# Transposes of an int8-style feed-forward moved from TensorE to DMAs on SyncE's queue

### Which function is being tuned?

```python
def _weight_quant(w):
    scale = 1.0 / jnp.clip(jnp.mean(jnp.abs(w)), 1e-05)
    wq = jnp.clip(jnp.round(w * scale), -1.0, 1.0) / scale
    return w + jax.lax.stop_gradient(wq - w)

def _act_quant(x):
    scale = 127.0 / jnp.clip(jnp.max(jnp.abs(x), axis=-1, keepdims=True), 1e-05)
    xq = jnp.clip(jnp.round(x * scale), -128.0, 127.0) / scale
    return x + jax.lax.stop_gradient(xq - x)

def _bitlinear(x, w):
    return jnp.einsum('bsi,oi->bso', _act_quant(x), _weight_quant(w))
...
gate = jax.nn.silu(_bitlinear(x, w_gate))
up = _bitlinear(x, w_up)
return _bitlinear(gate * up, w_down)
...
x = x + jnp.tanh(g_xattn[0]) * _L0_xattn_ref(_layernorm(x, axis=-1), ctx_1024, ...)
x = x + jnp.tanh(g_ffn[0]) * _L0_ffn_ref(_layernorm(x, axis=-1), w_gate, w_up, w_down)
```

### What was edited?

Rounding now adds and subtracts one constant, so a rounded value is a whole float32. ScalarE writes it as bfloat16 to SBUF (`xq_whole`, `hq_whole`, `bit_whole`), and a DMA on SyncE's queue transposes it from SBUF to SBUF. The transposes on TensorE and the evictions after them go. `hqT` has two buffers. The transposed weights lie in blocks of 128 x 128, and the matmuls read them through strided views. SyncE's queue, in order, now holds these DMAs among loads and stores. The steps of every engine are reordered, PSUM banks are assigned anew, and the loads at the start come in another order.

```diff
+        xqT = sb("xqT", [P, NT, ND, P], BF16)
+        w_bit = sb("w_bit", [P, NH * D], BF16)
+        hqT = [w_bit[:, i * H:(i + 1) * H].rearrange("p (k n) -> p k n", n=P) for i in range(2)]
+        xq = sb("xq", [P, NT, D], BF16)
+        hq = [place_c[:, i * H // 2:(i + 1) * H // 2].bitcast(BF16) for i in range(2)]
...
+            def bit_rows(n):
+
+                sp.wait_ge(bit_ok, n + 1)
+                if n == 2:
+                    sp.wait_ge(wsum_ok, 3)
+                sp.dma_start_transpose((wgT, wuT, wdT)[n][:], w_bit[:]).then_inc(bitT_ok, 16)
+
+            def xq_rows(b, p):
+
+                wait(sp, xq_ok, b, p + 1)
+                wait(sp, g_ps, b, 2 * p - 2)
+                wait(sp, u_ps, b, 2 * p - 2)
+                sp.dma_start_transpose(xqT[:, 2 * p:2 * p + 2, :, :], half(xq, p)).then_inc(xqT_ok[p].sem, 16)
+
+            def hq_rows(b, t):
+
+                wait(sp, hq_ok, b, t + 1)
+                sp.wait_ge(bitT_ok, 48)
+                wait(sp, d_ps, b, t - 1)
+                sp.dma_start_transpose(hqT[t % 2], hq[t % 2]).then_inc(hqT_ok[t % 2].sem, 16)
...
+            fetch_ctx(0, 0)
+            fetch_x(0, 0)
+            fetch_x(0, 1)
+            fetch_ctx(0, 1)
+            fetch_wkv()
+            fetch_w1()
+            fetch_x_again(0)
+            fetch_gate()
             fetch_wqo()
...
             fetch_x_again(2)
+            xq_rows(1, 0)
             fetch_ctx(4, 0)
             fetch_ctx(4, 1)
+            xq_rows(1, 1)
             fetch_x(5, 0)
             fetch_x(5, 1)
+            hq_rows(1, 0)
+            hq_rows(1, 1)
+            hq_rows(1, 2)
             store(1, 0)
+            hq_rows(1, 3)
             store(1, 1)
...
-            def hq_columns(b, t):
-
-                wait(act, hqT_ps, b, t + 1)
-                wait(act, d_ps, b, t)
-                nc.scalar.activation(hqT[:], bank_h(b, "hqT", t).rearrange("p (k n) -> p k n", n=P), ACT.Identity,
-                                     bias=unlift_col, scale=LIFT_SCALE).then_inc(hqT_ok.sem, 1)
...
+            def hq_whole(b, t):
+
+                c, n = rounded_of(t)
+                wait(act, c, b, n)
+                act.wait_ge(bit_ok, 3)
+                wait(act, hqT_ok[t % 2], b, 16 * (t // 2))
+                nc.scalar.activation(hq[t % 2], prod[t % 2], ACT.Identity, bias=unlift_col).then_inc(hq_ok.sem, 1)
...
-            def hq_rows(b, t):
-                c, n = hq_of(t)
...
-                for k in range(NH):
-                    last = nc.tensor.transpose(bank_h(b, "hqT", t)[:, k * P:(k + 1) * P], hq_h[t % 2][:, k * P:(k + 1) * P], ident_h[:])
-                last.then_inc(hqT_ps.sem, 1)
-
             def down(b, t):
-                wait(pe, hqT_ok, b, t + 1)
-                pe.wait_ge(bitT_ok, 6)
+                wait(pe, hqT_ok[t % 2], b, 16 * (t // 2 + 1))
+                pe.wait_ge(bitT_ok, 48)
...
                 for k in range(NH):
-                    last = nc.tensor.matmul(bank(b, "down", t)[:, 0:D], hqT[:, k, :], wdT[:, k, :],
+                    last = nc.tensor.matmul(bank(b, "down", t)[:, 0:D].rearrange("p (k n) -> p k n", n=P), hqT[t % 2][:, k, :], wdT[:].rearrange("p (k j) n -> p k j n", k=ND)[:, :, k, :],
```

More of the change, by code:

```diff
@@ L216, in flamingo_layer, with rounded_of @@
         amaxq_ok = count("amaxq_ok", NT)
[L217 to L226, removed]
+        amax_ok, xs_ok, sgate_ok, sup_ok, xr_ok, xq_ok = (
+            count(n, 2) for n in ("amax_ok", "xs_ok", "sgate_ok", "sup_ok", "xr_ok", "xq_ok"))
+        g_ps, u_ps, sg_ok, prod_ok, hm_ok, hfac_ok, hout_ok, hq_ok, d_ps, out_ok = (
+            count(n, 4) for n in ("g_ps", "u_ps", "sg_ok", "prod_ok", "hm_ok", "hfac_ok", "hout_ok",
+                                  "hq_ok", "d_ps", "out_ok"))
+        xqT_ok = [count(f"xqT_ok{p}", 16) for p in range(2)]
+        hqT_ok = [count(f"hqT_ok{i}", 32) for i in range(2)]
+        hc_hr_ok = count("hc_hr_ok", 8)
+        hr_act, hr_pool = count("hr_act", 2), count("hr_pool", 2)
+        def rounded_of(t):
+            return (hr_act if t % 2 else hr_pool), t // 2 + 1
         last_reader = {"kv": (e_lo_ok, 1), "den": (y_lo_ok, 1), "num": (yn_ok, 1), "S": (s_lo_ok, 1), "o": (r1_ok, 1),
                        "embT": (embT_lo_ok, 1), "kT": (kmax_ok, 1), "q": (th_ok, 1), "mx": (bias_ok, 1),
-                       "n1T": (n1T_lo_ok, 1), "h": (h_lo_ok, 1), "f": (r2_ok, 1), "xqT": (xqT_ok, 1), "gate": (sg_ok, 1),
-                       "up": (prod_ok, 1), "hqT": (hqT_ok, 1), "down": (out_ok, 1)}
+                       "n1T": (n1T_lo_ok, 1), "h": (h_lo_ok, 1), "f": (r2_ok, 1), "gate": (sg_ok, 1),
+                       "up": (prod_ok, 1), "down": (out_ok, 1)}
         block = stack.enter_context(nc.Block())
@@ L355, in _ @@
             fetch_x(2, 1)
+            bit_rows(1)
+            bit_rows(2)
             fetch_ctx(2, 0)
@@ L361, in _ @@
             fetch_ctx(3, 0)
+            xq_rows(0, 0)
             fetch_ctx(3, 1)
+            xq_rows(0, 1)
             fetch_x(4, 0)
             fetch_x(4, 1)
+            hq_rows(0, 0)
+            hq_rows(0, 1)
+            hq_rows(0, 2)
             store(0, 0)
+            hq_rows(0, 3)
             store(0, 1)
             fetch_x_again(2)
+            xq_rows(1, 0)
             fetch_ctx(4, 0)
             fetch_ctx(4, 1)
+            xq_rows(1, 1)
             fetch_x(5, 0)
             fetch_x(5, 1)
+            hq_rows(1, 0)
+            hq_rows(1, 1)
+            hq_rows(1, 2)
             store(1, 0)
+            hq_rows(1, 3)
             store(1, 1)
             fetch_x_again(3)
+            xq_rows(2, 0)
             fetch_ctx(5, 0)
             fetch_ctx(5, 1)
+            xq_rows(2, 1)
             fetch_x(6, 0)
             fetch_x(6, 1)
+            hq_rows(2, 0)
+            hq_rows(2, 1)
+            hq_rows(2, 2)
             store(2, 0)
+            hq_rows(2, 3)
             store(2, 1)
             fetch_x_again(4)
+            xq_rows(3, 0)
             fetch_ctx(6, 0)
             fetch_ctx(6, 1)
+            xq_rows(3, 1)
             fetch_x(7, 0)
             fetch_x(7, 1)
+            hq_rows(3, 0)
+            hq_rows(3, 1)
+            hq_rows(3, 2)
             store(3, 0)
+            hq_rows(3, 3)
             store(3, 1)
             fetch_x_again(5)
+            xq_rows(4, 0)
             fetch_ctx(7, 0)
             fetch_ctx(7, 1)
+            xq_rows(4, 1)
+            hq_rows(4, 0)
+            hq_rows(4, 1)
+            hq_rows(4, 2)
             store(4, 0)
+            hq_rows(4, 3)
             store(4, 1)
             fetch_x_again(6)
+            xq_rows(5, 0)
+            xq_rows(5, 1)
+            hq_rows(5, 0)
+            hq_rows(5, 1)
+            hq_rows(5, 2)
             store(5, 0)
+            hq_rows(5, 3)
             store(5, 1)
             fetch_x_again(7)
+            xq_rows(6, 0)
+            xq_rows(6, 1)
+            hq_rows(6, 0)
+            hq_rows(6, 1)
+            hq_rows(6, 2)
             store(6, 0)
+            hq_rows(6, 3)
             store(6, 1)
+            xq_rows(7, 0)
+            xq_rows(7, 1)
+            hq_rows(7, 0)
+            hq_rows(7, 1)
+            hq_rows(7, 2)
             store(7, 0)
+            hq_rows(7, 3)
             store(7, 1)
@@ L735, in bit_round, with bit_whole @@
                                      scale=wscale[:, n:n + 1]).then_inc(rounded, 1)
[L737 to L741, removed]
-                for i in range(2):
-                    if n < 2:
-                        dst, src = (wgT, wuT)[n][:, i, :], bit_bank(n, i)
-                    else:
-                        dst, src = wdT[:, 4 * i:4 * i + 4, :], bit_bank(n, i).rearrange("p (k n) -> p k n", k=4)
-                    nc.scalar.activation(dst, src, ACT.Identity, bias=unlift_col, scale=LIFT_SCALE).then_inc(bitT_ok, 1)
+            def bit_whole(n):
+                act.wait_ge(clipped, n + 1)
+                if n:
+                    act.wait_ge(bitT_ok, 16 * n)
+                nc.scalar.activation(w_bit[:], raw_bit[n].rearrange("p k n -> p (k n)"), ACT.Identity,
+                                     bias=unlift_col).then_inc(bit_ok, 1)
             def normalise(b, n, p):
@@ L835, in token_quantise @@
                                                 scale=xs[:, t:t + 1])
-                last.then_inc(xq_ok.sem, 1)
+                last.then_inc(xr_ok.sem, 1)
             def product_scales(b, p):
@@ L1106, in _ @@
-            copy_values(4, 2)
-            normalise_tile(3, 2)
-            normalise_tile(3, 3)
-            exp_keys(4, 3)
-            e_upper(4, 2)
-            copy_values(4, 3)
             n1_upper(3, 0)
             n1_upper(3, 1)
+            hq_whole(1, 2)
+            exp_keys(4, 0)
+            normalise(2, 2, 0)
+            exp_keys(4, 1)
+            quantise(1, 3)
+            exp_keys(4, 2)
+            normalise(2, 2, 1)
+            hq_whole(1, 3)
+            exp_keys(4, 3)
@@ L1114, in _ @@
+            copy_values(4, 0)
```

(437 more changed lines are left out.)

1119 lines of the change are left out of this document (480 added, 639 removed), and 16 rows, old and new, of the table BANK.

### Where does the old version spend its time?

The page is one execution under the profiler, slowest core; times in us unless marked ns, Lnnn a source line. Parts: engine busy times, 40 slices in busy tenths (PEclk is TensorE's granted clock), DMA queues, the critical chain, the costliest instruction groups (busy, mean ns, idle before and its releaser), DMA issues.

```text
span 553.5 us, 10265 instructions
## 1 busy us (share of the span) xinstructions
PE 505.9 (91%) x3270; PEld 412.3 (74%) x3270; DVE 426.3 (77%) x974; ACT 380.0 (69%) x627; POOL 245.2 (44%) x384
## 2 busy tenths in 40 slices
PE   0389999999999999999999999999999999999474
PEld 0378788988877887788877897788778877877332
DVE  3883997766899769976999679975988688858564
ACT  2667866648576877697667877677658866877474
POOL 3654106229512870359223951277114922547410
PEclk9998999999999999999999999999999999999588
DMA  7835001101200211011200120012001100010101
GB/s 258 259 92 190 2 0 39 40 1 38 77 2 1 78 40 39 1 40 38 78 1 12 67 76 2 1 46 70 1 2 39 40 0 1 14 62 5 37 3 38
DMA packets 25608, 25.31 MB, mean 46 GB/s; under 512 B 3538, under 2 KB 24532, under 8 KB 25556
## 3 DMA queue, kind: packets, MB, share of 16 engines
q1 hardware_dynamic: 24720, 24.65, 14.0%
q10 hardware_dynamic: 836, 0.01, 0.1%
HBM read 20.46 MB, written 4.19 MB: 45 GB/s over the span
## 4 chain that ended last, share of the span: by engine, by line
PE 82%; DVE 6%; issue 3%; ACT 3%; POOL 2%; DMA 2%; SPq 1%; ACTq 1%; POOLq 0%; DVEq 0%
PE ps L2348 53%; PE ps L2488 10%; PE ps L2515 5%; PE ps L2507 3%; PE ps L2417 3%; PE ps L2393 1%; PE ps L2365 1%; PE ps L2442 1%; ACT hqT L874 1%; PE ps L2425 1%; DVE ps L1555 1%; DMA bkv_row<-in_L_xattn_bv_dram 1%; PE ps L2356 1%; DMA x_in<-in_x_dram 1%; PE ps L2318 1%
## 5 line engine op out<-in xcount | busy, mean ns | idle before, releaser
L436 POOL TENSOR_TENSOR mv<-mv,cols 128x2 f32<-128x2 f32 x64 | 12.6, 197 | 169.1 <-DVE mv L1504 169.1
L822 ACT ACTIVATE h_hi<-ps,cols 128x512 fp32r<-128x512 f32 x64 | 44.0, 690 | 51.6 <-PE ps L2348 51.3
L2348 PE MATMUL ps<-w_hi,h_hi 128*128 128x256 f32 x256 | 74.9, 292 | 0.0
L2348 PE MATMUL ps<-w_hi,h_lo 128*128 128x256 f32 x256 | 71.4, 279 | 0.0
L2348 PE MATMUL ps<-w_lo,h_hi 128*128 128x256 f32 x256 | 71.4, 279 | 0.0
L874 ACT ACTIVATE hqT<-ps,cols 128x1024 bf16<-128x1024 f16 x32 | 35.6, 1113 | 32.0 <-PE ps L2507 31.9
L1555 DVE RECIPROCAL ps<-ps 128x512 f32<-128x512 f32 x16 | 53.7, 3359 | 4.3 <-PE ps L2425 4.3
L2348 PE MATMUL ps<-n1T_hi,w_hi 128*128 128x512 f32 x128 | 52.2, 408 | 1.1 <-DVE y_lo L1572 1.0
L1590 DVE TENSOR_TENSOR h_lo<-ps,h_hi 128x512 fp32r<-128x512 f32 x64 | 42.7, 684 | 12.6 <-ACT ps L827 12.3
L2348 PE MATMUL ps<-n1T_hi,w_lo 128*128 128x512 f32 x128 | 50.6, 395 | 0.0
L2348 PE MATMUL ps<-n1T_lo,w_hi 128*128 128x512 f32 x128 | 50.5, 394 | 0.0
(11 more groups left out here) (180 smaller groups left out, 1508.2 us busy)
## 6 DMA issues: line engine op xcount, KB each, us to landing
x_in<-in_x_dram SPq DMA_DIRECT2D x16, 256.0 KB, 2.9
emb<-in_ctx_dram SPq DMA_DIRECT2D x16, 256.0 KB, 3.0
work<-in_x_dram SPq DMA_DIRECT2D x8, 512.0 KB, 3.7
out_dram<-work SPq DMA_DIRECT2D x16, 256.0 KB, 2.1
work<-in_L_xattn_w_dram SPq DMA_DIRECT2D x2, 1024.0 KB, 10.0
place_c<-in_L_xattn_pos_bias_dram SPq DMA_DIRECT2D x1, 1024.0 KB, 7.4
work<-in_L_ffn_w_gate_dram SPq DMA_DIRECT2D x1, 1024.0 KB, 5.7
work<-in_L_ffn_w_up_dram SPq DMA_DIRECT2D x1, 1024.0 KB, 6.2
```

What stands on the lines that cost most here:

```text
L822: nc.scalar.activation(h_hi[:, m % RING, :], bank(b, "h", m), ACT.Relu, bias=b1_col[:, m:m + 1]).then_inc(h_hi_ok.sem, 1)
L2348: last = nc.tensor.matmul(dst, lhsT, rhs, start=(i == 0 and not begun), stop=(i == n - 1 and ends))
```

### What were the times without the change?

| | |
|---|---|
| time, median of 3 runs | 554.49 us (552.69 to 555.13) |
| time of the profiled execution | 555.27 us |
| its span in the trace | 553.5 us |
| mean granted clock of TensorE | 0.974 of full speed |
| TensorE busy | 505.9 us (91%) |
| VectorE / ScalarE / GpSimd busy | 426.3 / 380.0 / 245.2 us |

### What was predicted before the run?

The prediction took TensorE to bound the kernel over most of its length, with dependent steps setting the time at the end. Its sum was 554.5 - 16.4 (transposes) + 7 (exposures) - 1 (earlier loads) = 544 us, range 533 to 560.

### What happened to the run time?

The edit saved 2.7% of the run time.

The changed kernel takes 539.01 us (538.64 to 539.16, four runs) against 554.32 us for the kernel before (552.69 to 555.13, now the median of four runs): a ratio of 0.9727, 95% interval 0.9704 to 0.9749. It is faster by 15.3 us. The profiled execution spans 537.4 us (553.5 before).

The account below looks back on a forecast made before the run.

Parts of the forecast that it names:

- The mechanism: Steady part: TensorE is the limit, busy 59.94 of 60 us, so removing 292 transposes at 0.056 us each saves 16.4 us.
- The sum of the middle: Before 500 us: 192 transposes of products and 52 of tokens removed, at about 0.056 us each.
- the earlier loads: At the start: loading tokens earlier may give 1 us.
- two or three exposures add about 7 us: At the end: transposing DMAs of 3 to 5 us stay exposed two or three times, adding about 7 us.
- The cover in the middle: Steady part: up to a few microseconds of DMA latency per transpose disappear behind other matmuls of the new order.
- The prediction's way to be slower: Transposing DMAs of 10 us or more, four or five exposed in the tail, SyncE's queue delayed: near 570 us; slower 0.17.

### Why was the prediction right?

The forecast was 544 us, in the range 533 to 560, and faster; the time is 539.01 us. Below, the middle is the stretch from about 120 us, where the first batch is nearly through the cross-attention layer, to about 50 us before the last instruction, where the last batch is; the start and the end lie on either side. The mechanism was right. That the forecast is only 5 us off is in part luck: the middle gained 3.8 us more and the end lost 6.3 us less than forecast, and the start, 4.4 us worse than forecast, hid part of both.

**The main cause: TensorE was the limit for 386.5 us, and the change takes transposes off it.** The argument was that TensorE is busy 59.94 of 60 us in the steady part, so that each transpose is paid for in full. With the DMAs and the new order kept and 368 idle transposes given back to TensorE, the kernel took 554.28 us, the time of the kernel before (554.79 beside it). The price per transpose, read as 0.056 us from the chain of waits, measured 0.054 us: 248 idle transposes lengthened the middle by 13.5 us. A row of the mean duration would have misled: 256 transposes of products at 225 ns each would be 57.6 us, yet they fill 20.3 us, because they overlap; the chain shows the rate.

**The sum of the middle was a little small.** The forecast took the 244 transposes of products and tokens before 500 us, 13.7 us; TensorE stayed the limit a little longer, and the middle held 256, which makes 14.3. The middle shortened by 17.5 us. With 248 transposes given back, 13.5 returned. The other 4.0 us belong, but for about 0.4, to what this run kept: the order, the banks, the second buffer, the layout of the operands. They were not separated further, and their cause stays open. They are no waits of TensorE, which was idle for 1.8 us of the middle before and 1.0 after.

**The start gave nothing in the profiled execution.** The 48 transposes of the bit matrices (2.7 us) and the earlier loads (1 us) were to gain 3.7 us; the start came out at 120.6 instead of 119.9 us. There the granted clock was 0.75 between 30 and 60 us, against 0.89 before; from 25 to 35 us it stood at 0.50, the lower of its two levels (1.2 GHz). In the run in which each product's DMA came later, which does the same work up to that point, the clock over the start was 1.00 and the start took 117.5 us; with the transposes given back, and 48 of them there, it took 120.1 us at 0.99. So at nearly the full clock 48 transposes more cost 2.6 us there, which is the price forecast, and the slow start of the profiled execution, at the low clock, hid them. What the earlier loads gave is not separated. Each start is one execution, and what lowered the clock was not tested.

**The mis-sized step: "two or three exposures add about 7 us" at the end.** An exposure is a transpose that the end has to wait for. The count and the latency were right: the last chain holds two transposing DMAs, 2.43 and 3.04 us. But the end grew by only 0.7 us, from 47.1 to 47.8. The prediction added the exposures to the old chain, and the chain is another one. The old one held 3.8 us of transposes on TensorE and 8.1 us of their evictions on ScalarE behind the second cut; the new one holds 5.5 us of DMAs and 1.8 us of conversions ahead of them. In the new order it runs through VectorE's products and maxima (11.1 us), and the other seven waits of TensorE for transposes lie beside it. In the old order of steps the same DMAs made an end of 65.6 us. The order, which the prediction treated as cover for the steady part, is worth 17.8 us at the end (the banks and the first loads included).

**The cover in the middle was right, with little to spare.** The forecast that up to a few microseconds of latency per transpose disappear behind other matmuls held for the 3.1 us measured: TensorE waits for no transpose there. With each product's DMA held back by about 1.8 us the middle grew from 369.0 to 382.8 us and the kernel took 557.83 us, 0.9% more than the kernel before (552.99 beside it). The prediction's way to be slower was DMAs of 10 us or more apiece; about 5 us were enough to lose the gain. And the order is not an accessory: the DMAs in the old order of steps took 611.12 us.

The Trainium skill, "VectorE: DVE Perf Modes", section "The three transpose paths", gives 390 ns for a 128 x 128 bfloat16 block on TensorE and 1309 ns by DMA. Neither figure is the price here: eight blocks in a row cost TensorE 0.46 us, and eight blocks in one DMA land after 3.1 us.

### What carries over to other kernels?

Where one engine is busy without a break, price the work to be removed by its share of the chain, not by its mean duration, and move it even to a path with several times the latency, provided the steps between producer and consumer are reordered in the same change; the DMAs without that reordering made this kernel 56 us slower than before. Then ask how much spare cover is left, by delaying the new path on purpose. A dependent end is to be traced again in its new order instead of adding the new latencies to the old chain.

### What did the runs show of the hardware?

- A transposing DMA from SBUF to SBUF of 256 KB landed 3.1 us after issue and one of 128 KB after 2.4 us; a plain store of 256 KB to memory took 2.1 us and a plain load of 256 KB from memory 3.0 us. The Trainium skill, "Advanced Engine Details and Errata", section "X-Bar Transpose (TRN2)", calls transposing DMAs as fast as regular ones; the trace shows 1.0 us more than the store and 0.1 us more than the load, and no plain DMA of this size between two places in SBUF was run.
- Its issue holds SyncE's queue for 1.23 us, where a plain store of the same size holds it for 0.38 us (0.39 in the changed kernel).
- Waits on transposes in the middle came in one run with a lower clock and in another without. With the old order TensorE was idle for 38.7 us of the middle, the mean clock there was 0.97, and nearly the same matmuls were busy for 14.1 us longer. With each product's DMA held back it was idle for 12.8 us, the clock stayed at 1.00, and the same matmuls were busy for 2.1 us longer.
